# Sums over blocks of nodes held in PSUM banks, in a graph network on one core of a Trainium2 chip

**Profile.** One profiled execution on the slowest core, in us unless ns is written; L12 is line 12 of the kernel. 1 busy time (PEld: TensorE's weight loads), 2 busy tenths in 40 slices (PEclk: granted clock), 3 DMA queues, 4 the chain that ended last, 5 costly groups with the idle time before them and its releaser, 6 DMA issues. The chain is left out here.

```text
span 7171.1 us, 81594 instructions
## 1 busy us (share of the span) xinstructions
PE 5414.2 (76%) x18223; PEld 3346.0 (47%) x18223; DVE 4515.0 (63%) x11056; ACT 1124.3 (16%) x3582; POOL 4755.1 (66%) x4726
## 2 busy tenths in 40 slices
PE   5878999669666666247777888868888877787788
PEld 3445777545444444123334776533333345455544
DVE  5555556568677666658887666954444455555548
ACT  0000000352222222146663000200000000000014
POOL 6777667668777777767774000877777777777750
PEclk8676777989888888579998555975665578888869
DMA  5454444334999999367885333443333354444435
GB/s 152 154 155 150 133 133 139 110 99 150 311 313 310 306 309 310 100 191 237 241 242 167 102 99 97 128 122 103 104 104 104 105 116 134 134 131 135 134 117 180
DMA packets 700020, 1175.49 MB, mean 164 GB/s; under 512 B 108183, under 2 KB 494340, under 8 KB 699428
## 3 DMA queue, kind: packets, MB, share of 16 engines
q0 software_dynamic: 228896, 646.14, 30.3%
q1 hardware_dynamic: 462020, 492.18, 22.0%
q10 hardware_dynamic: 8640, 31.95, 1.5%
HBM read 882.33 MB, written 287.53 MB: 163 GB/s over the span
## 5 line engine op out<-in xcount | busy, mean ns | idle before, releaser
L1995 PE MATMUL l_sums<-big 128*128 128x256 f32 x3520 | 1597.6, 560 | 431.0 <-DMA big<-x_rows,idx_tab 206.3
L1995 PEld LDWEIGHTS l_sums<-big 128*128 128x128 f32 x3520 | 768.6, 256 | 1262.3 <-DMA big<-x_rows,place_tab 701.8
L1139 POOL DMA_INDIRECT bin_rows<-staging,place_tab x832 | 1006.3, 1209 | 297.0 <-issue 246.9
L455 POOL DMA_INDIRECT big<-in_x,idx_tab x880 | 882.3, 1003 | 335.7 <-issue 225.9
L1971 POOL DMA_INDIRECT big<-x_rows,idx_tab x880 | 873.3, 992 | 269.5 <-issue 240.3
L1033 POOL DMA_INDIRECT big<-kv_rows,idx_tab x880 | 853.5, 970 | 283.0 <-issue 229.7
L1971 POOL DMA_INDIRECT big<-x_rows,place_tab x880 | 849.9, 966 | 278.2 <-issue 251.0
L473 PE MATMUL l_sums<-big 128*128 128x257 f32 x1760 | 720.5, 556 | 134.0 <-DMA big<-in_x,idx_tab 112.3
L1395 PE MATMUL ws_sums<-big 128*128 128x264 f32 x1760 | 572.4, 448 | 301.0 <-DVE big L1416 189.1
L2015 DVE TENSOR_TENSOR big<-l_sums,big 128x256 f32 x880 | 372.9, 424 | 553.6 <-PE l_sums L1995 544.4
L1073 PE MATMUL es_q<-big 128*128 x1760 | 671.1, 481 | 8.1 <-DVE big L1099 5.3
(11 more groups left out here) (276 smaller groups left out, 7126.7 us busy)
## 6 DMA issues: line engine op xcount, KB each, us to landing
v_edge<-big SPq DMA_DIRECT2D x880, 128.0 KB, 4.2
big<-v_edge SPq DMA_DIRECT2D x440, 256.0 KB
bin_rows<-big SPq DMA_DIRECT2D x110, 520.0 KB
sims<-bin_rows SPq DMA_DIRECT2D x110, 520.0 KB
staging<-in_edges ACTq DMA_DIRECT2D x60, 520.0 KB
gate_rows<-big SPq DMA_DIRECT2D x49, 512.0 KB
big<-gate_rows SPq DMA_DIRECT2D x49, 512.0 KB
staging<-in_edges SPq DMA_DIRECT2D x44, 520.0 KB
```

The source lines that it names most:

```text
L455: pool.indirect_dma_start(ring[:, u, 0:D], None, table, bass.IndirectOffsetOnAxis(ap=k.idx[:, s:s + 1], axis=0)).then_inc(s_row[u], 16)
L1139: pool.indirect_dma_start(k.bin_rows, bass.IndirectOffsetOnAxis(ap=k.place[:, c:c + 1], axis=0), k.staging[:, g % 2, j, :], None).then_inc ...
L1995: pe.matmul(sums[u % 4][:, 0:D], onehot[:, u % HALF, :], ring[:, u, :], start=True, stop=True).then_inc(s_sum, 1)
```

**Starting point.**

| | us |
|---|---|
| median of three runs (7185.44 to 7189.73) | 7186.88 |
| the profiled execution, its own time | 7172.86 |
| its span | 7171.1 |
| PE / DVE / POOL / ACT busy in it | 5414.2 / 4515.0 / 4755.1 / 1124.3 |

**Task.**

```python
qe = q[:, c, :]
ke = k[:, r, :]
ve = v[:, r, :]
sim = jnp.einsum('hed,hed->eh', qe, ke) * scale
m = jax.ops.segment_max(sim, c, num_segments=bs)
p = jnp.exp(sim - m[c])
s = jax.ops.segment_sum(p, c, num_segments=bs)
attn = p / s[c]
out_e = attn.T[..., None] * ve
...
agg = jax.ops.segment_sum(out_e, c, num_segments=bs)
...
edge_proj = edge_attr @ W_sum + b_sum
sum3d = jax.ops.segment_sum(edge_proj, src, num_segments=num_nodes)
```

**Patch.**

- In `weighted_sums` and `attr_sums` a block of nodes gets a bank (block number modulo 4), and all matmuls of the block accumulate in it (`start=False`; the banks are cleared once by `clear_banks`). PE, not DVE, now reads the block numbers into registers, takes the bank's address from them, and waits ahead of each matmul until `s_free` has reached the block's number. ACT waits until a block's last step is done, copies the bank to SBUF and writes zeros to it (`take_banks`, twice 49 copies in each stage). DVE's adds are gone, and so are the two memsets of the sums.
- In `weighted_sums` DVE makes the 0/1 matrices by `compare` and copies the weights, four steps at a time; ACT's three ops are gone. `load_oct` moves from ACT's queue to SP's, one after each 12 steps of value rows.
- `EARLY_OCTS` falls by 9: POOL scatters 3 octets in `softmax_weights` and 71 in `weighted_sums`.
- In `bin_positions` the eight float32 matmuls of 49 columns become one of 392 columns, whose moving operand DVE makes by one multiplication (`widen`).
- `step_tables` and `bin_positions` add one to the block numbers and make a row of the steps at which blocks end; users of the numbers subtract the one.

```diff
+BANKS = 4
+BANK = 512
+NODE_BITS = 63
+STEP_BITS = 1023
...
-EARLY_OCTS = PROJECT_OCTS + 12
+EARLY_OCTS = PROJECT_OCTS + 3
+WS_PACE = 12
...
-def load_steps(nc, engine, row, it, top):
+def load_steps(nc, engine, row, it):
 
     return nc.values_load_multi_w_load_instructions(
-        row[0:1, bass.ds(it * U, U)], engines=[engine.engine], min_val=0, max_val=top,
-        skip_runtime_bounds_check_because="step_tables clamps the entries")[1]
...
+def bank_of(block, width):
+
+    return bass.ds((block % BANKS) * BANK, width)
+
+
+def clear_banks(pe, k, sums, zeros, s_sum, s_free):
+
+    for b in range(BANKS):
+        pe.matmul(sums[:, b * BANK:(b + 1) * BANK], zeros[:, 0:P], zeros[:, :], start=True, stop=True)
+    pe.sem_inc(s_free, BANKS)
+    pe.sem_inc(s_sum, 1)
+
+
+def take_banks(act, k, ends, sums, width, place, s_sum, s_taken, s_free, first=0):
+
+    for w in range(NW):
+        bank = sums[:, (w + 1) % BANKS * BANK:(w + 1) % BANKS * BANK + width]
+        act.wait_ge(s_sum, ends[w] & STEP_BITS)
+        act.copy(place(w), bank).then_inc(s_taken, 1)
+        act.wait_ge(s_taken, first + w + 1)
+        act.copy(bank, k.zero[:, 0:1].to_broadcast([P, width])).then_inc(s_free, 1)
...
 
             pe.wait_ge(s_hot, OCTS + g + 1)
+            if g == 0:
+                pe.wait_ge(s_line, 12)
             if g >= 2:
                 pe.wait_ge(s_taken, 2 * g - 2)
             out = spread[g % 2]
             pe.matmul(out[:, 0:OCT * NW], above, hot[:, g % 2, :, :].rearrange("p r w -> p (r w)"), start=True, stop=False)
-            for j in range(OCT):
-                c = g * OCT + j
-                ins = pe.matmul(out[:, j * NW:(j + 1) * NW], base[:, c:c + 1].to_broadcast([NW, P]),
-                                k.ident[0:NW, 0:NW], start=False, stop=(j == OCT - 1))
-            ins.then_inc(s_spread, 1)
+            pe.wait_ge(s_wide, g + 1)
+            pe.matmul(out[:, 0:OCT * NW], k.ones[0:NW, :], wide[:, g % 2, :, :].rearrange("v r w -> v (r w)"),
+                      start=False, stop=True).then_inc(s_spread, 1)
...
+        def widen(g):
+
+            if g >= 2:
+                dve.wait_ge(s_spread, g - 1)
+            dve.tensor_tensor(wide[:, g % 2, :, :], k.ident[0:NW, 0:NW].unsqueeze(1).to_broadcast([NW, OCT, NW]),
+                              base[:, g * OCT:(g + 1) * OCT].unsqueeze(2).to_broadcast([NW, OCT, NW]),
+                              ALU.mult).then_inc(s_wide, 1)
...
+                for n in range(s // WS_PACE, (s + 2) // WS_PACE):
+                    if EARLY_OCTS + 2 + n < OCTS:
+                        load_oct(sp, k, EARLY_OCTS + 2 + n)
...
-            def away(s):
-
-                q = s // QUAD
-                for j in range(QUAD):
-                    act.activation(distance[:, q % 2, j, :], k.iota_row[:, :], ACT.Abs, bias=k.dst[:, s + j:s + j + 1],
-                                   scale=-1.0).then_inc(s_away, 1)
-
-            def hot(s):
-
-                q = s // QUAD
-                act.wait_ge(s_away, s + QUAD)
-                if s >= HALF:
-                    act.wait_ge(s_sum, s + QUAD - HALF)
-                act.activation(onehot[:, s % HALF:s % HALF + QUAD, :], distance[:, q % 2, :, :], ACT.Relu,
-                               bias=k.ones[:, 0:1], scale=-1.0).then_inc(s_hot, QUAD)
-
-            def side(s):
-
-                if s >= HALF:
-                    act.wait_ge(s_sum, s + 2 - HALF)
-                act.copy(weighted[:, s % HALF:s % HALF + 2, D:], k.sims[:, s * HEADS:(s + 2) * HEADS].rearrange(
...
-                for n in range(s // 14, (s + QUAD) // 14):
-                    if EARLY_OCTS + 2 + n < OCTS:
-                        load_oct(act, k, EARLY_OCTS + 2 + n)
+            take_banks(act, k, load_ends(nc, act, k.ends), sums, AW, lambda w: k.acc[:, sum_window(w, AW)],
+                       s_sum, s_taken, s_free)
...
+            pe.wait_ge(s_zeros, 1)
+            clear_banks(pe, k, sums, zeros, s_sum, s_free)
             for s in range(STEPS):
+                if s % U == 0:
+                    node = load_steps(nc, pe, k.win, s // U)
 
                 if s % 2 == 0:
                     pe.wait_ge(s_weight, s + 2)
-                    pe.wait_ge(s_side, s + 2)
                 if s % QUAD == 0:
                     pe.wait_ge(s_hot, s + QUAD)
-                if s >= 4:
-                    pe.wait_ge(s_acc, s - 3)
-                pe.matmul(sums[s % 4][:, 0:AW], onehot[:, s % HALF, :], weighted[:, s % HALF, :],
-                          start=True, stop=True).then_inc(s_sum, 1)
+                    pe.wait_ge(s_side, s + QUAD)
+                pe.wait_ge(s_free, node[s % U] & NODE_BITS)
+                pe.matmul(sums[:, bank_of(node[s % U], AW)], onehot[:, s % HALF, :], weighted[:, s % HALF, :],
+                          start=False, stop=True, skip_group_check=True).then_inc(s_sum, 1)
 
         @block.vector
         def _(dve):
...
+            def hot(s):
+
+                if s >= HALF:
+                    dve.wait_ge(s_sum, s + QUAD - HALF + 1)
+                compare(dve, k, onehot[:, s % HALF:s % HALF + QUAD, :], None, k.dst[:, s:s + QUAD]).then_inc(s_hot, QUAD)
+                dve.tensor_scalar(weighted[:, s % HALF:s % HALF + QUAD, D:], k.sims[:, s * HEADS:(s + QUAD) * HEADS].rearrange(
+                    "p (s h) -> p s h", h=HEADS), 1.0, None, ALU.mult).then_inc(s_side, QUAD)
...
-            def add(s, win):
-                dve.wait_ge(s_sum, s + 1)
-                if s:
-                    dve.wait_ge(s_acc, s)
-                here = k.acc[:, sum_window(win, AW)]
-                dve.tensor_tensor(here, sums[s % 4][:, 0:AW], here, ALU.add).then_inc(s_acc, 1)
-
-            weigh(0)
-            weigh(2)
-            dve.memset(k.acc, 0.0).then_inc(s_zero, 1)
-            dve.wait_ge(s_zero, 1)
-            for s in range(STEPS):
-                if s % U == 0:
-                    win = load_steps(nc, dve, k.win, s // U, NW - 1)
-                if s % 2 == 0 and s + 4 < STEPS:
-                    weigh(s + 4)
-                add(s, win[s % U])
+            dve.memset(zeros[:, :], 0.0).then_inc(s_zeros, 1)
+            for s in range(0, STEPS, QUAD):
+                hot(s)
+                weigh(s)
+                weigh(s + 2)
 
...
+        @block.scalar
+        def _(act):
+            take_banks(act, k, load_ends(nc, act, k.bin_ends), sums, EW, lambda w: acc[:, w * EW:(w + 1) * EW],
+                       s_sum, s_taken, s_free)
...
+            pe.wait_ge(s_zeros, 1)
+            clear_banks(pe, k, sums, zeros, s_sum, s_free)
             pe.wait_ge(s_one, 1)
             for s in range(STEPS):
                 q, r = s // OCT, s % OCT
+                if s % U == 0:
+                    node = load_steps(nc, pe, k.bin_win, s // U)
 
                 if r == 0:
                     pe.wait_ge(s_in[q % RING], 16 * (q // RING + 1))
-                pe.wait_ge(s_hot, s + 1)
-                if s >= 4:
-                    pe.wait_ge(s_acc, s - 3)
-                pe.matmul(sums[s % 4][:, 0:EW], onehot[:, s % HALF, :], ring[:, q % RING, r, 2:2 + EW],
-                          start=True, stop=True).then_inc(s_sum, 1)
+                if s % QUAD == 0:
+                    pe.wait_ge(s_hot, s + QUAD)
+                pe.wait_ge(s_free, node[s % U] & NODE_BITS)
+                pe.matmul(sums[:, bank_of(node[s % U], EW)], onehot[:, s % HALF, :], ring[:, q % RING, r, 2:2 + EW],
+                          start=False, stop=True, skip_group_check=True).then_inc(s_sum, 1)
 
...
-            def add(s, win):
-                dve.wait_ge(s_sum, s + 1)
-                if s:
-                    dve.wait_ge(s_acc, s)
-                here = acc[:, bass.ds(win * EW, EW)]
-                dve.tensor_tensor(here, sums[s % 4][:, 0:EW], here, ALU.add).then_inc(s_acc, 1)
-
             dve.memset(ring[:, :, :, ER:ER + 1], 1.0).then_inc(s_one, 1)
-            dve.memset(acc, 0.0).then_inc(s_zero, 1)
-            dve.wait_ge(s_zero, 1)
-            tables(0)
-            hot(0)
-            for s in range(STEPS):
-                if s % U == 0:
-                    win = load_steps(nc, dve, k.bin_win, s // U, NW - 1)
-                if s % OCT == 2 and s + OCT < STEPS:
-                    tables(s // OCT + 1)
-                if s % QUAD == 0 and s + QUAD < STEPS:
-                    hot(s + QUAD)
-                add(s, win[s % U])
+            dve.memset(zeros[:, :], 0.0).then_inc(s_zeros, 1)
+            for s in range(0, STEPS, QUAD):
+                if s % OCT == 0:
+                    tables(s // OCT)
+                hot(s)
...
```

108 lines of the change are left out of this document (59 added, 49 removed).

**Effect.** Run time went down by 5.8%.

The changed kernel takes 6765.35 us in the median of eight runs (6761.9 to 6784.28), against 7186.73 for the kernel before on the same chip (eight runs, 7178.07 to 7190.64): a ratio of 0.9419, 95% interval 0.9409 to 0.9429. The forecast was 6845, so the range holds it, and the forecast is 80 us too high. The profiled execution took 6757.51 us with a span of 6755.7, 7.8 under the median.

The account below looks back on a forecast made before the run. Each stage had its own bound: PE in first_gather's second half, POOL's scatters in the softmax, DVE in attr_sums and, in phase with scatters, weighted_sums. 7172.86 - 45 - 257 - 40 + 14 = 6845 us, range 6740 to 6970.

Parts of the forecast that it names:

- The sum T: weighted_sums: time of an octet's eight scatters, bare cost plus delays by two-input DVE work; 11.35 us, 1.42 a scatter.
- a scatter that comes at any moment: weighted_sums: scatters meet DVE's two-input instructions at random and wait on average half of what is left of 0.60 us.
- The stretch of 8 us for a steady start: weighted_sums: some 8 us until the first octets are loaded and scattering is steady, moving the end from 3823 to 3831.
- the forecast's own bound, 3876: Time taken as the end of weighted_sums in the kernel before; the forecast end of 3831 against it gave -45.
- rival 3: weighted_sums: scatters fall in phase with DVE at 1.585 us each, 900 us, +42, 6932 in all; chance 0.10.
- Rival 2: weighted_sums: scatters undelayed by DVE, 724 us, -134, 6756 in all; chance 0.15.
- The 0.05 for the handshake: attr_sums: 0.05 us a step added to PE's passes and number load, within the forecast 0.38 a step.
- rival 4: attr_sums: mask and address stand bare between matmuls, 0.30 us, at half clock 0.87 a step, +175, 7277 in all; chance 0.05.
- rival 1: attr_sums: PE stays at half clock, 474 us, -125, and -20 in the gather, 6997 in all; chance 0.10.
- The forecast's sign of being wrong: attr_sums: PE idling long at L1498 with releasers other than the loads of octets would show the forecast wrong.
- the waits of 84.3 for DVE's marks: first_gather, second half: PE's 84.3 us of waiting for DVE were taken to stay, giving 0 as the upper end.
- The low end, -66: first_gather: gathers beside PE's ranking drop from 1.447 us to the first half's 1.290, -66 against the chosen -40.

Follow-up runs that it names:

- e12: The kernel before with the weights brought to PSUM, so that DVE's weighings read one operand from SBUF: 7177.11 us, ratio 0.9993.
- e5: The change with the weights and the comparisons' column numbers in PSUM in weighted_sums: 6741.72 us, ratio 0.9382.
- e2: The kernel before with 3 instead of 12 octets scattered in the softmax and an octet's load after each 12 steps: 7172.06 us, ratio 1.0002.
- e9: The change with 12 octets scattered in the softmax and an octet's load after each 14 steps instead of 12: 6760.04 us, ratio 0.9420.
- e10: The change without block numbers in attr_sums (every 18 steps a block, sums wrong) and a ring of five octets: 6667.25 us, ratio 0.9278.
- e7: The change with the register mask and the wait ahead of each attr_sums matmul done twice: 6844.36 us, ratio 0.9521.
- e4: The change with the eight float32 ranking matmuls of 49 columns an octet put back, and no widen: 6832.95 us, ratio 0.9524.

**Why the prediction held, and where it was off.**

**The softmax.** -90.6 forecast, -92.2 measured. The reading of the earlier trace rows was right: the exponential ends the stage once the scatters are out of its way.

**weighted_sums: the price of a scatter was too high, and the reason given for the pace before was wrong.** The term was 805 us, at 1.42 us a scatter; it is 778 at 1.370 (first scatter to the end of the last). The sum T = 10.2 + 8 x (9 x 0.60 x 0.60 / 2)/T gave 0.144 us of delay a scatter, 82 us in all; the trace has 38.6. The step that failed is "a scatter that comes at any moment". 319 scatters start while a comparison or a weighing is running. Of the 149 in its first 0.5 us, 133 are longer, and most end as if they had started 0.56 us into it, so the 0.60 was near. Of the other 170 only 13 are longer. Spread evenly over the 0.69 us of such an instruction, the 319 would have lost some 72 us (0.56 x 0.56 / 2 / 0.69 each); they come late in it more often than not, and what sets their moment isn't known. The stretch of 8 us for a steady start doesn't show either. With softmax and weighted_sums together at -88.1 instead of -45, 43 of the 80 us are here; on the forecast's own bound, 3876, it is -80, and 35.

The larger mistake cost nothing in the number. The prediction read 1.54 us a scatter as a scatter's price before, and rival 3 carried it over. e12 shows that POOL did not set that pace: without any delay the stage is as long. So what the change gains here isn't fewer delays; it takes the adds off the chain of rows, POOL becomes the bound, and only then is a delay worth something (e5: 30 us). And fewer scatters in the softmax gain nothing by themselves, neither in the kernel before (e2) nor after (e9).

**Rival 2** would have given 6756 for the whole, close to the time measured, but it isn't what happened: scatters are delayed, by 38.6 us. With softmax and weighted_sums at -88 where that rival has -134, the time came near it by the gather and the distance of the profiled run from the median. The Trainium skill, page "SBUF — State Buffer", section "Who interferes with whom", infers from a probe that tensor_tensor doesn't stall the making of descriptors. The runs here disagree: with both operands of tensor_tensor in SBUF 146 of 568 scatters are longer, with one in PSUM none (e5), and before the change 1.187 us becomes 0.968 (e12). They agree with that section's other rule, that an instruction with two SBUF inputs contends with a GpSimd instruction that reads SBUF, if a scatter counts as one: its offsets lie in `place_tab` in SBUF.

**attr_sums.** 0.38 us a step forecast, 0.370 measured (325.3/880). On the forecast's bounds, 3876 to 4475, that makes -266 for its -257; that the table shows -257.4 is chance, as its stage begins at the first pass. The parts are a little different: the load takes 0.068 a step (1.09/16) where 0.084 was counted. The 0.05 for the handshake is there in size, as the 818 steps without a long stop take 0.291 in the mean against 0.252 in the median, but its makeup wasn't taken apart. And 0.25 for two passes is 0.252 as it stands, but not for the reason given: e10 has 0.224 without the register work, and e7 shows that each further instruction of PE's sequencer comes on top. So rival 4's mechanism is real. What it lacked is size: taking out mask, wait and address saves 0.028 us a step (0.252 - 0.224), where it had 0.30 for them; a second mask and wait cost 0.090 (e7), so at 0.224 another limit has taken over. The clock rose to 0.99, against its half clock and rival 1's. The forecast's sign of being wrong, long idle times of PE at L1498, did show (58.2 us, put down to DVE), but these are the loads of numbers, which the sum had priced.

**first_gather.** -40 forecast, -63.2 and 6.8 behind it. The step that failed is the bound by "the waits of 84.3 for DVE's marks": they were not a limit of DVE's own. `mark` waits for PE's ranking two octets back, so as PE got ahead they fell to 30.1; with the old ranking back they are 86.6 (e4). The low end, -66, was the better value, with 1.298 us a gather below the 1.31 to 1.38 that were named, and the 7 us until gin_mlp were not seen: with PE behind, the last add came 11.3 us after the last gather, now 4.9, and the closing work of the positions follows it.

**The sum.** The stages account for 73 us of the 80; the other 6 are the distance of the profiled run from the median, 7.8 us after and 14.0 before.
